# Filter rows one pair of packs sooner, result fetched in half tiles, averages at other packs, additions on Pool

## What was changed

- The filter rows of a pair of packs are asked for when the pair before is begun, two packs sooner than before; the stores of the filters of tiles 1 to 3 and the copies that they need move to earlier packs (FR_STORE_AT, SPREAD_TAPS_AT).
- ACT fetches the result of a tile in two halves, after packs 6 and 9 counted from the tile's first pack, instead of in one piece right after its last pack. The weights that lie in YN are stored before the packs.
- For tiles 0 and 1 two of the four additions to X run on Pool; those left on DVE start one pack later. The additions of tile 2 stay on DVE and its statistics are taken in one go.
- PE averages mean and spread one pack sooner, and ACT takes the root one pack sooner.

```diff
--- before.py
+++ after.py
@@ -83,14 +83,17 @@
 LAG = 4
 AHEAD = 3
-ADD_AT, MEASURE_AT = 4, 6
-MEAN_AT, SPREAD_AT, ROOT_AT = 2 * PPT, 2 * PPT + 1, 2 * PPT + 2
+ADD_AT, MEASURE_AT = 5, 6
+POOL_ADDS = 2
+MEAN_AT, VAR_AT = 2 * PPT - 1, 2 * PPT + 2
+Y_HALF = PPT // 2
+Y_FIRST, Y_SECOND = PPT - 2, PPT + 1
 HIGHS_AT = {2 * PPT + 3 + m: (m,) for m in range(CHUNKS)} | {
     3 * PPT + 4 + m: (CHUNKS + 2 * m, CHUNKS + 2 * m + 1) for m in range(CHUNKS // 2)}
-FR_STORE_AT = (4, 10, 16)
-SPREAD_TAPS_AT = {8: 2, 14: 3}
+FR_STORE_AT = (1, 6, 12)
+SPREAD_TAPS_AT = {4: 2, 10: 3}
 SHARED, LOWS_MEANWHILE, LOWS_EARLY = CHUNKS + 2, 2, 3
 assert LOWS_EARLY + 3 * LOWS_MEANWHILE >= CHUNKS and SHARED + 2 * LOWS_MEANWHILE <= (CT - 2) * CHUNKS
 X_MEAN_AT = 28
@@ -423,6 +426,10 @@
         def y_in_place(p0, p1, g):
             return bass.AP(YN, (p0 * PC + g) * HW, [[GC * HW, (p1 - p0) * PACK], [HW // SV, SV], [1, HW // SV]])
+        def y_landed(i, t):
+            return (i * (2 * CT + 1) + 2 * t + 2 + (t == CT - 1)) * GC * 16
         def y_stored(t, p0, p1, g):
@@ -492,6 +499,7 @@
                     sp.wait_ge(cw_split, 2)
                     apart(sp)
+                    sp.dma_start(CWD.ap(), YN[:, :].bitcast(F16)).then_inc(cw_stored, 16)
                 else:
                     sp.wait_ge(o_done, (i + 1) * OUTS)
@@ -543,23 +551,21 @@
                     for h in range(2):
                         sp.dma_start(filters_in_slot(0, 1, g, h), filters_stored(0, 1, g)).then_inc(raw_first, 16)
                 for k in range(PACKS):
-                    if k == PAIR:
+                    if k in FR_STORE_AT:
+                        store_filters(FR_STORE_AT.index(k) + 1, 0, P, fr_stored[FR_STORE_AT.index(k) + 1])
+                    ahead = k + PAIR
+                    if k == 0:
+                        fetch_filters(0)
                         sp.wait_ge(fr_stored[0], (i + 1) * 16)
                         apart(sp)
-                    if k in FR_STORE_AT:
-                        store_filters(FR_STORE_AT.index(k) + 1, 0, P, fr_stored[FR_STORE_AT.index(k) + 1])
-                    if k and k % PPT == 0:
-                        sp.wait_ge(fr_stored[k // PPT], (i + 1) * 16)
-                        apart(sp)
-                    if k % PAIR == 0:
-                        fetch_filters(k // PAIR)
+                    if k % PAIR == 0 and ahead < PACKS:
+                        if ahead % PPT == 0:
+                            sp.wait_ge(fr_stored[ahead // PPT], (i + 1) * 16)
+                            apart(sp)
+                        fetch_filters(ahead // PAIR)
                     if k >= X_RING:
                         fetch_x(k)
-                    if i == 0 and k == X_RING + 1:
-                        sp.dma_start(CWD.ap(), YN[:, :].bitcast(F16)).then_inc(cw_stored, 16)
                     if k == PPT + 7:
                         sp.dma_start(W1f, w1T).then_inc(w1_in, 16)
@@ -568,7 +574,6 @@
                 for s in range(Y_RING):
                     sp.wait_ge(y_out[s], (i + 1) * PACKS // Y_RING * 16)
                     apart(sp)
-                sp.wait_ge(x1_added, (i * CT + CT) * ADDS)
                 for g in range(GC // 2, GC):
                     sp.dma_start(y_in_place(PPT - 2, PPT, g), y_stored(CT - 1, PPT - 2, PPT, g)).then_inc(y_in, 16)
                 if more:
@@ -678,10 +683,15 @@
             def add_last_tile(i):
-                pool.wait_ge(y_in, (i + 1) * (CT + 1) * GC * 16)
+                add(i, CT - 1, range(SH - 1, SH))
+            def add(i, t, cols):
+                pool.wait_ge(y_in, y_landed(i, t))
                 apart(pool)
-                xv, yv = residual(CT - 1, SH - 1)
-                pool.tensor_tensor(xv, xv, yv, ALU.add).then_inc(x1_added, 1)
+                for c in cols:
+                    xv, yv = residual(t, c)
+                    pool.tensor_tensor(xv, xv, yv, ALU.add).then_inc(x1_added, 1)
             def scaled(i, nt):
@@ -745,6 +755,9 @@
                 pool.memset(TW[:, 0:PACK * TOEP].bitcast(F32), 0.0).then_inc(t_zeroed, 1)
                 pool.memset(TW[:, PACK * TOEP:ARENA].bitcast(F32), 0.0).then_inc(raw_zeroed, 1)
                 pool.memset(N[:, T1_AT:T1_AT + PACK * TOEP].bitcast(F32), 0.0).then_inc(t_zeroed, 1)
+                for t in range(2):
+                    add(i, t, range(SH - POOL_ADDS, SH))
                 pool.wait_ge(w1_split, i + 1)
                 apart(pool)
@@ -900,17 +913,13 @@
                     for h in range(2):
                         act.dma_start(filters_in_slot(0, 1, g, h), filters_stored(0, 1, g)).then_inc(raw_first, 16)
-                def fetch_y(t, p0, p1):
-                    if t == 0 and i == 0:
-                        act.wait_ge(cw_stored, 16)
+                def fetch_y(t, p0, p1, groups):
+                    for s in range(Y_RING):
+                        stored = i * PACKS + t * PPT + p1
+                        act.wait_ge(y_out[s], (stored + Y_RING - 1 - s) // Y_RING * 16)
                         apart(act)
-                    for s in range(Y_RING):
-                        act.wait_ge(y_out[s], (i * PACKS + t * PPT + p1) // Y_RING * 16)
-                        apart(act)
-                    act.wait_ge(x1_added, (i * CT + t + 1) * ADDS)
-                    for g in range(GC if p1 < PPT or t < CT - 1 else GC // 2):
+                    for g in groups:
                         act.dma_start(y_in_place(p0, p1, g), y_stored(t, p0, p1, g)).then_inc(y_in, 16)
                 for k in range(PACKS):
@@ -927,13 +936,18 @@
                     act.wait_ge(ys_ready, (c + 1) * PACK)
                     act.dma_start(bass.AP(YD, k * PC * HW, [[PIX, P], [P * PIX, PACK], [1, PIX]]),
                                   YS[:, s, :].rearrange("p (g n) -> p g n", g=PACK)).then_inc(y_out[s], 16)
-                    t, q = divmod(k, PPT)
-                    if q == PPT - 1 and t < CT - 1:
-                        fetch_y(t, 0, PPT)
-                    if k == PACKS - 2:
-                        fetch_y(CT - 1, 0, PPT - 2)
-                    if tile_at(k, ROOT_AT) is not None:
-                        root(tile_at(k, ROOT_AT), 1)
+                    if tile_at(k, Y_FIRST) is not None:
+                        if k < PPT and i == 0:
+                            act.wait_ge(cw_stored, 16)
+                            apart(act)
+                        act.wait_ge(x1_added, (i * CT + tile_at(k, Y_FIRST) + 1) * ADDS)
+                        fetch_y(tile_at(k, Y_FIRST), 0, Y_HALF, range(GC))
+                    if tile_at(k, Y_SECOND) is not None:
+                        fetch_y(tile_at(k, Y_SECOND), Y_HALF, PPT, range(GC))
+                    if k == PACKS - 1:
+                        fetch_y(CT - 1, Y_HALF, PPT - 2, range(GC))
+                    if tile_at(k, VAR_AT - 1) is not None:
+                        root(tile_at(k, VAR_AT - 1), 1)
                     for m in HIGHS_AT.get(k, ()):
                         if m == CHUNKS:
@@ -942,7 +956,7 @@
                                 apart(act)
                         high(i, m)
                 root(CT - 2, 1)
-                fetch_y(CT - 1, PPT - 2, PPT)
+                fetch_y(CT - 1, PPT - 2, PPT, range(GC // 2))
                 for m in range(2 * CHUNKS, (CT - 1) * CHUNKS):
                     high(i, m)
                 root(CT - 1, 1)
@@ -1288,7 +1302,7 @@
                 def y_whole(t):
-                    v.wait_ge(y_in, (i * (CT + 1) + t + 1 + (t == CT - 1)) * GC * 16)
+                    v.wait_ge(y_in, y_landed(i, t))
                 def measure_x1(t, ks):
@@ -1305,18 +1319,21 @@
                     if t:
                         if n == ADD_AT:
                             y_whole(t - 1)
-                        if ADD_AT <= n < MEASURE_AT:
-                            add(t - 1, range((n - ADD_AT) * 2, (n - ADD_AT) * 2 + 2))
-                        if n >= MEASURE_AT:
+                            add(t - 1, range(SH - POOL_ADDS))
+                        if n == ADD_AT + 1 and t == CT - 1:
+                            add(t - 1, range(SH - POOL_ADDS, SH))
+                        if n >= MEASURE_AT and t < CT - 1:
                             measure_x1(t - 1, range((n - MEASURE_AT) * 4, (n - MEASURE_AT) * 4 + 4))
-                    if tile_at(k, MEAN_AT - 1) is not None:
-                        mean_in(tile_at(k, MEAN_AT - 1), 1)
-                    if tile_at(k, SPREAD_AT) is not None:
-                        spread_in(tile_at(k, SPREAD_AT), 1, 1.0)
-                    if tile_at(k, ROOT_AT) is not None:
-                        variance(tile_at(k, ROOT_AT), 1, 1.0)
-                    if tile_at(k, ROOT_AT + 1) is not None:
-                        scale_out(tile_at(k, ROOT_AT + 1), 1)
+                        if n == PPT - 1 and t == CT - 1:
+                            measure_x1(t - 1, range(CHUNKS))
+                    if tile_at(k, MEAN_AT) is not None:
+                        mean_in(tile_at(k, MEAN_AT), 1)
```

(12 more changed lines are left out.)

## The computation

```
def _L0_conv_ref(x, ...):
    key = softmax over pixels of (K_w x + K_b)              # 49 maps
    filters = einsum('bcn,bnk->bck', query, key)            # (b, c, 7, 7)
    filters = conv0_w filters + conv0_b ; norm over (c, 7, 7) ; * ln_w + ln_b ; relu
    filters = conv1_w filters + conv1_b
    out = conv_general_dilated(x_r, filters as (b*c, 1, 7, 7), padding 3, feature_group_count=b * c)
def _L1_conv_ref(x, ...):
    A = WA x + bA ; Bm = softmax(WB x + bB) ; Vm = softmax(WV x + bV)   # over 128 channels
    gd = einsum('bmn,bkn->bmk', A, Bm) ; Z = gd Vm ; out = WR Z + bR
x = x + _L0_conv_ref(_gn(x), ...)
x = x + _L1_conv_ref(_gn(x), ...)
```

## Baseline

| | us |
|---|---|
| median of 3 runs | 944.48 (941.64 to 984.04) |
| the profiled execution | 948.96 |
| its span, slowest core (core 5) | 947.2 |
| spans of the cores | 923.3 to 947.2 |
| busy PE / DVE / ACT / POOL | 638.6 / 609.9 / 387.3 / 290.8 |

### One profiled run, no edit

One profiled execution on the slowest core, in us unless ns is written; L12 is line 12 of the kernel. 1 busy time (PEld: TensorE's weight loads), 2 busy tenths in 40 slices (PEclk: granted clock), 3 DMA queues, 4 the chain that ended last, 5 costly groups with the idle time before them and its releaser, 6 DMA issues.

```text
span 947.2 us, 19715 instructions; the slowest of 8 cores (923.3 to 947.2 us)
## 1 busy us (share of the span) xinstructions
PE 638.6 (67%) x8044; PEld 531.0 (56%) x8044; DVE 609.9 (64%) x1055; ACT 387.3 (41%) x825; POOL 290.8 (31%) x245
## 2 busy tenths in 40 slices
PE   0243856776868473399977674796686847069987
PEld 0243846776868371266633573796686835046643
DVE  4767563347688386769777745453859477774447
ACT  1784421111122436376697641121122443376620
POOL 2656450000032328432267205000004333652210
PEclk9997777888998786689999796798987978589989
DMA  8744026978865722984069993588792833000017
GB/s 261 261 173 173 2 62 164 238 203 226 232 174 124 195 62 86 342 267 191 1 191 276 338 307 85 156 224 235 210 246 81 226 105 94 17 1 1 2 69 286
DMA packets 133147, 155.97 MB, mean 165 GB/s; under 512 B 42432, under 2 KB 108480, under 8 KB 127424
## 3 DMA queue, kind: packets, MB, share of 16 engines
q1 hardware_dynamic: 90176, 121.42, 42.7%
q10 hardware_dynamic: 42880, 33.28, 12.5%
HBM read 83.37 MB, written 71.30 MB: 163 GB/s over the span
## 4 chain that ended last, share of the span: by engine, by line
PE 33%; DVE 25%; DMA 17%; ACT 11%; SPq 5%; issue 5%; ACTq 3%; POOL 2%; DVEq 0%; POOLq 0%
PE bank L1609 11%; PE bank L1583 10%; DVE TW L1276 6%; DMA convolved<-YS 6%; DVE X L1287 5%; SPq L523 4%; PE bank L1655 3%; ACT N L832 3%; DVE N L1077 3%; PE bank L1508 3%; DMA RAW<-filters 3%; DMA out<-RAW 2%; ACT N L809 2%; PE bank L1527 2%; ACTq L914 2%
## 5 line engine op out<-in xcount | busy, mean ns | idle before, releaser
L1583 PE MATMUL bank<-XS,TW 128*128 128x120 f16 (+1 forms) x2304 | 167.6, 246 | 107.7 <-DVE TW L1276 103.9
L1583 PEld LDWEIGHTS bank<-XS,TW 128*128 128x128 f16 x2304 | 163.4, 113 | 110.9 <-issue 91.6
L924 ACT ACTIVATE YS<-bank,SCM 128x128 f32<-128x128 f32 x256 | 73.0, 368 | 281.6 <-PE bank L1583 200.0
L654 POOL TENSOR_SCALAR N<-X,NRM 128x512 f32<-128x512 f32 x48 | 66.0, 1380 | 311.0 <-DVEq L1327 256.0
L1609 PE MATMUL bank<-N 128*128 128x384 f16 x768 | 145.9, 344 | 10.3 <-ACT YS L924 7.2
L1583 PE MATMUL bank<-XS,N 128*128 128x120 f16 (+1 forms) x2304 | 136.1, 221 | 10.8 <-DMA XS<-normalized 5.5
L1583 PEld LDWEIGHTS bank<-XS,N 128*128 128x128 f16 x2304 | 132.1, 99 | 12.5 <-DMA XS<-normalized 6.2
L1609 PEld LDWEIGHTS bank<-N 128*128 128x128 f16 x768 | 78.7, 103 | 61.2 <-issue 18.7
L809 ACT ACTIVATE N<-X,NRM 128x512 f16<-128x512 f32 x64 | 80.7, 1303 | 46.0 <-issue 29.8
L1276 DVE COPY TW<-RAW 32x1536 f16<-32x1536 f16 x88 | 59.0, 670 | 61.9 <-DMA RAW<-filters 44.5
L1117 DVE BATCH_NORM_STATS2 ST<-X 128x6 f32<-128x512 f32 x128 | 80.3, 679 | 15.4 <-POOL X L684 8.9
(11 more groups left out here) (144 smaller groups left out, 1036.0 us busy)
## 6 DMA issues: line engine op xcount, KB each, us to landing
XS<-normalized SPq DMA_DIRECT2D x64, 288.0 KB, 5.5
X<-x SPq DMA_DIRECT2D x16, 1024.0 KB, 17.9
convolved<-YS ACTq DMA_DIRECT2D x64, 256.0 KB, 4.7
YN<-convolved ACTq DMA_DIRECT2D x24, 512.0 KB
RAW<-filters SPq DMA_DIRECT2D x160, 60.0 KB, 4.3
normalized<-N SPq DMA_DIRECT2D x4, 2304.0 KB, 8.9
normalized<-N SPq DMA_DIRECT2D x8, 1152.0 KB, 19.7
layer<-X SPq DMA_DIRECT2D x4, 2048.0 KB, 15.8
```

Of the source, the lines that this page charges most:

```text
L654: pool.tensor_scalar(o, rows(t, ph), NRM[:, 0, t:t + 1], NRM[:, 1, t:t + 1], ALU.mult, ALU.add).then_inc(xn_ready, 1)
L924: act.activation(YS[:, s, at], bank[k % B_RING][:, at], ACT.Copy, scale=SCM[:, n:n + 1]).then_inc(ys_ready, 1)
L1583: mm = pe.matmul(o, lhs, rhs, start=(n == 0 and wl == 0 and xl == 0), stop=(n == len(blocks) - 1 and wl == 1))
```

## Forecast, written ahead of the run

It took PE's waits in the convolution for weights that DVE copies, DVE itself waiting, as the limit. Savings of some 65 us less 25 to 30 us left about 38 us: 906 us, 8 times in 10 between 878 and 938 us.

## On the chip

Run time went down by 3.5%.

The kernel after takes 913.58 us (median of 4 runs, 902.9 to 941.82), the kernel before in the same rounds 943.25 us; the ratio is 0.9648, 95% interval 0.9557 to 0.9738. The profiled execution of after took 911.23 us and its slowest core spans 909.1 us. The change makes the kernel 3.5% faster.

A forecast was written before the change was run, and what follows sets the result against it.

The forecast's parts named there:

- the step on the filter rows: DVE's waits in the convolution: asking two packs sooner removes nearly all of 87.6 us, saving 50 us at 0.57 per us.
- the step on the averages: DVE's 7.9 us wait per image for PE's group average: placing averages one pack sooner saves some 9 us.
- The additions on Pool: Two additions per tile leaving DVE, about 2 us each, 8 us per image; perhaps 4 us of that on the path.
- The fetch in halves: ACT no longer waits for a store before fetching the result; counts little, as PE hardly waits for ACT.
- What was given back: Busy DMA engines and filter transfers queued ahead of XS make PE wait more for XS: 25 to 30 us off.
- The way to the other side: Earlier filter rows and stores crowd the DMA engines, delaying XS about 1 us per pack; eats 65 us, leaves 945 us.

## Review

### Why the prediction was right in its sum and wrong in its terms

The kernel takes 913.58 us where 906 was forecast, 3.5% faster than before (943.25 us). The sum was 65 us of savings less 25 to 30 us given back, about 38 us. The packs, that is the two stretches of the convolution, became 34.0 us shorter. The terms behind the sum were wrong in ways that cancelled, so that it came out near is luck.

**The main cause.** DVE comes less late with the weights of the packs, because two kinds of its waits went together: those for filter rows, which are asked for two packs sooner, and those for the averages on PE and the root on ACT, which come one pack sooner. With these two parts alone in the kernel before it took 907.91 us, a ratio of 0.9626 (0.955 to 0.9702), where the whole change has 0.9648 (0.9557 to 0.9738). The earlier filter rows alone gave 0.9968, the sooner averages and root alone 0.9844; added up that would be 1.9%, together they give 3.7%. DVE builds the weights of each pack in order, and at different packs it stood waiting either for filter rows (59.9 us in the packs of both images) or for averages and root (41.3 us). Both kinds held up the same chain.

The sooner averages are enough as the partner of the filter rows, but they are not the only one. With the averages and the root put back and all else of the change kept, the ratio was 0.9682 (0.9616 to 0.9747), and most of the gain was still there. With the filter rows put back instead it was 0.9799. So the rest of the change (the fetch in halves, the additions on Pool and at a later pack, the earlier store of the weights) brings some 2.9% to the earlier filter rows when the averages stay late (0.9968 to 0.9682), and nothing when they come sooner (0.9626 and 0.9648). It can take the place of the sooner averages; which part of it does, and what the rest is worth alone, was not tried.

**Where the step on the filter rows failed.** It was that asking two packs sooner removes 87.6 us of waits and so 50 us of time, by the 0.57 us that PE lost for each us in one gap. The waits did go (59.9 to 1.7 us), but with this part alone the packs took 390.9 us instead of 391.9. The price of one gap was carried over to all of them, as if DVE had nothing else to wait for. DVE only came earlier to the next places: its waits for the root rose from 25.4 to 34.9 us, for the result in YN from 0 to 17.6 us, and PE's waits for XS from 13.8 to 31.4 us. At one root DVE waited 10.98 us instead of 3.81, and PE started the next pack at 273.65 us instead of 272.64, after 13.80 us of idle time instead of 5.61. With the averages and the root already moved, the same part took the packs from 372.6 to 356.2 us, 16 us, a third of what was forecast.

**Where the step on the averages failed.** It counted 7.9 us of waits per image for the mean and came to 9 us in all. It left out the wait for the root on ACT, which is the second largest of DVE's waits in the kernel before from 145 to 365 us:

```profile
DVE NS L1048 <- ACT NS L805: 20.0, 3, 14.0
```

The longest of the three, in the same kernel from 305 to 340 us:

```profile
321.30 1.14 ACT L924 ACTIVATE YS<-bank,SCM 128x128 f32<-128x128 f32 x4 [5.41 <-DMA convolved<-YS]
...
322.89 0.20 ACT L805 ACTIVATE NS<-NS 128x1 f32<-128x1 f32 x1 [0.44 <-ACT YS L924]
...
323.13 0.17 DVE L1048 RECIPROCAL NS<-NS 128x1 f32<-128x1 f32 x1 [14.05 <-ACT NS L805]
...
328.74 6.46 PE L1583 MATMUL bank<-XS,TW 128*128 128x128 f16 x72 [14.10 <-DVE TW L1276]
```

ACT takes the root in its turn, behind the scaling of a later pack. It was busy with earlier work until 315.9 us and then waited 5.41 us for a store of the result to land before it could scale that pack. One pack sooner, that wait is gone (25.4 to 0.7 us), and this part alone made the packs 19.3 us shorter (391.9 to 372.6), twice the forecast.

**The additions on Pool** were to bring about 4 us. With all additions back on DVE the kernel took 909.7 us, a ratio of 0.9586 that can't be told from 0.9648. While Pool adds to tile 0, DVE's own additions take 3.3 us each instead of 2.0, and the four copies behind them 4.92 us instead of 2.29; with Pool's additions left out altogether the ratio was 0.9487. DVE gave away eight additions and was still 15.2 us busier than before (625.1 against 609.9): with all additions on DVE they took it 64.7 us and its copies of filter rows 160.0, with eight of them on Pool 53.6 and 180.5. The Trainium skill's page "SBUF — State Buffer", section "SBUF: two separate sides", says of the port pair that DVE and GpSimd share: "The shared pair is an **exclusive lock**, not a bandwidth split". The trace agrees: the two additions of each engine and the copies, told one after the other from undisturbed durations, make 3.95 + 2 x 2.85 + 2.29 = 11.9 us, and side by side they took 11.4 us. At tile 1 two additions on Pool took 6.03 us, little more than the 5.7 us of two undisturbed ones, and four copies that DVE ran meanwhile took 7.43 us instead of 2.30.

**The fetch in halves** was said to count little. It counted against the change: with the result fetched whole and all else kept the kernel took 900.42 us, a ratio of 0.9491 (0.9444 to 0.9538), below the interval of the whole change. In the kernel after, ACT waited for stores, scaled a pack and then issued the second half, which took it 2.47 us, right in front of a root for which DVE waited 6.11 us; with the whole fetch DVE found that root ready. Over both images the waits for the root are 11.7 us with halves and 4.8 without. That this is the cause is argued, not shown. Also open is why the additions on Pool brought 1.8% with the result fetched whole (0.9671 without them, 0.9491 with them) and nothing with halves.

**What was given back** was put at 25 to 30 us through later arrival of XS, the normalized pixels of a pack, and the load on the DMA engines. PE's waits for XS did rise, but from 13.8 to 21.8 us only. Most of the gap between 65 us and what came was never there to be given back: the filter rows' term was too large, with 16 us in place of 50 once the averages had moved.

**The way to the other side**, XS delayed by about 1 us per pack until nothing is left, did not happen in the whole change. With the filter rows alone the gain did vanish, partly that way: PE waited 17.6 us more for XS over 64 packs, some 0.3 us per pack.

### What to carry to other kernels

Before pricing a wait that a change removes, list every other wait of the same engine in the same stretch, small and single ones too: an engine that works in order only arrives earlier at the next one, and a cure may be worth nothing until its partner is cured as well (0.3% and 1.6% alone, 3.7% together), or until another change takes the partner's place. Test parts both ways, alone on the kernel before and taken out of the kernel after, since the two prices can differ: the earlier filter rows brought 0.3% alone and 1.5% taken out of the whole, the sooner averages 1.6% alone and 0.3% taken out, a difference within the intervals. And weigh where on an in-order engine a short step stands that another engine waits for: the root is 0.20 us of work, and DVE waited 25.4 us for it in the kernel before.

### What the hardware showed that was not expected

An addition of 128x1024 fp32 takes 2.0 us on DVE and 2.85 us on Pool when each runs alone. Started together, two of each took 6.62 and 9.07 us, and the four copies of 32x1536 fp16 that DVE ran behind its additions took 4.92 instead of 2.29 us: side by side they took almost the sum of their times. In the kernel after, first two additions of Pool beside copies of DVE, then one undisturbed addition of Pool:

```profile
265.52 7.43 DVE L1290 COPY N<-RAW 32x1536 f16<-32x1536 f16 x4 [1.21 <-PE bank L1600]
266.49 6.03 POOL L694 TENSOR_TENSOR X<-X,YN 128x1024 f32<-128x1024 f32 x2 [37.01 <-DMA YN<-convolved]
...
362.72 2.85 POOL L694 TENSOR_TENSOR X<-X,YN 128x1024 f32<-128x1024 f32 x1
```

Moving a part of DVE's work to Pool freed no time on DVE while both were at it.
